# Graph attention layer: projecting the next group's edges before the current group's sums

## The diff under test

TensorE now does the one-hot transposes and the edge projections of group g + 1 in slot g, behind the first q half of g and ahead of its second half and of the sum products (`ahead_of`); those of group 0 stand ahead of the loop. The zeroing of the sum banks moves behind the second q half, and the transposition of the scores from the start of one slot to the end of the slot before it (`turn`). On ScalarE the copy to `hot_t` is that of g + 1 (`turned_of`), the one-hot matrices are built two groups ahead, and the copy `hot1` stands before that. On VectorE the block sum moves from the start of the slot to behind the first half of the scores. The last turn of the loop is written out, so that nothing is fetched past the end; the initial counts of `s_edge` and a wait on `s_jointd` are adapted.

```diff
@@ slots, stages @@
-            with eng.Fori(1, PAIRS) as i:
+            with eng.Fori(1, PAIRS - 1) as i:
                 for s in range(8):
                     slot(i, s)
+            for s in range(8):
+                slot(PAIRS - 1, s)
...
+            turn = c if s % 4 == 0 and not (early and s < 4) and not (last and s >= 4) else None
@@ SyncE @@
-                        sp.wait_ge(s_jointd, 16)
+                        sp.wait_ge(s_jointd, 64)
@@ VectorE, slot1 @@
                 if soft is not None:
                     ends_of(soft, i, s)
-                if e is not None:
-                    evac_of(e)
...
-                        dve.wait_ge(s_edge[j], 1 + g + 1)
+                        dve.wait_ge(s_edge[j], 2 + g + 1)
...
                 if g is not None:
                     half(0)
+                if e is not None:
+                    evac_of(e)
                 if n is not None:
@@ ScalarE, slot1 @@
-                if g is not None:
-                    act.wait_ge(s_hott, g + 1)
-                    if not (type(i) is int and i == 0 and s < 2):
-                        act.wait_ge(s_q[1], g - 1)
-                    act.sem_inc(s_hop_act, 1)
-                    S_.activation(hot_t[:, p, :, :], bank(0).bitcast(bf16).rearrange("p (s e) -> p s e", s=G), ACT.Copy).then_inc(s_hotc, 1)
...
-                if g is not None:
-                    hot_of(g + 1, (s + 1) % 8)
+                if g is not None and not (type(i) is int and g + 1 >= NG):
+                    turned_of(g + 1, 1 - p, type(i) is int and i == 0 and s < 1)
                 if n is not None:
...
                     S_.activation(hot1[:, p, :, :], hot[:, (s + 8 - LAG) % 8, :, :], ACT.Copy).then_inc(s_conv, 1)
+                if g is not None and not (type(i) is int and g + 2 >= NG):
+                    if n is not None:
+                        act.wait_ge(s_conv, n + 1)
+                    hot_of(g + 2, (s + 2) % 8)
...
+            def turned_of(n, p, early=False):
+                act.wait_ge(s_hott, n + 1)
+                if not early:
+                    act.wait_ge(s_q[1], n - 1)
+                act.sem_inc(s_hop_act, 1)
+                S_.activation(hot_t[:, p, :, :], bank(0).bitcast(bf16).rearrange("p (s e) -> p s e", s=G), ACT.Copy).then_inc(s_hotc, 1)
@@ TensorE @@
-                pe.sem_inc(s_edge[k], 1)
+                pe.sem_inc(s_edge[k], 2)
@@ TensorE, slot1 @@
-                if soft is not None:
-                    (transposition of the scores of chunk soft)
                 if g is not None:
                     blocks = load_blocks(pe, G * g)
-                    (transposes of g into bank 0, edge projections of g into banks 1 and 2)
+                if g is not None:
+                    pe.wait_ge(s_hotc, g + 1)
+                    q_half(0)
...
-                if g is not None:
-                    pe.wait_ge(s_hotc, g + 1)
-                    q_half(0)
-                if n is not None:
-                    pe.wait_ge(s_evac, 1 + n)
-                    (zeroing of banks 4 to 6)
+                if g is not None and not (type(i) is int and g + 1 >= NG):
+                    ahead_of(g + 1, (s + 1) % 8, 4 * i + (s + 1) // 2)
...
                 if g is not None:
                     q_half(1)
+                if turn is not None:
+                    (transposition of the scores of chunk turn)
                 if n is not None:
+                    pe.wait_ge(s_evac, 1 + n)
+                    (zeroing of banks 4 to 6)
...
+            def ahead_of(n, s, half):
+                pe.wait_ge(s_hotr, n + 1)
+                if not (type(n) is int and n == 0):
+                    pe.wait_ge(s_hotc, n)
+                for m in range(G):
+                    ins = T_.transpose(bank(0).bitcast(bf16)[:, m * P:(m + 1) * P], hot[:, s, m, :], identb[:, :])
+                ins.then_inc(s_hott, 1)
+                pe.wait_ge(s_attr1[s % 2], 16 * G * half + 16 * G)
+                for j in range(2):
+                    pe.wait_ge(s_kve[j], 1 + n)
+                    for m in range(HALF):
+                        ins = T_.matmul(bank(1 + j)[:, m * F:(m + 1) * F], attr_g[:, s % 2, HALF * j + m, :], we_s[:, :], start=True, stop=True)
+                    ins.then_inc(s_edge[j], 1)
+
+            ahead_of(0, 0, 0)
```

More of the change, by code:

```diff
@@ L518, in stages @@
             soft = c if s % 4 == 1 and not (early and s < 4) and not (last and s > 4) else None
+            turn = c if s % 4 == 0 and not (early and s < 4) and not (last and s >= 4) else None
             late = c if s % 4 == 2 and not (early and s < 4) and not (last and s > 4) else None
-            return None if last else g, n, e, soft, late
+            return None if last else g, n, e, turn, soft, late
         block = ctx.enter_context(nc.Block())
@@ L1118, in slot1 @@
             def slot1(i, s, last=False):
-                g, n, e, soft, late = stages(i, s, last)
+                g, n, e, turn, soft, late = stages(i, s, last)
                 k, p = s % 4, s % 2
@@ L1416, in slot1 @@
                     S_.activation(ex_row, diff, ACT.Exp, scale=float(C) ** -0.5).then_inc(s_exp, 1)
+            def turned_of(n, p, early=False):
[4 more added lines that the diff above has]
+                S_.activation(hot_t[:, p, :, :], bank(0).bitcast(bf16).rearrange("p (s e) -> p s e", s=G), ACT.Copy).then_inc(s_hotc, 1)
             act.wait_ge(s_x1d, 16)
             hot_of(0, 0)
+            turned_of(0, 0, early=True)
+            hot_of(1, 1)
             slots(act, slot1)
@@ L1625, in slot1 @@
             def slot1(i, s, last=False):
-                g, n, e, soft, late = stages(i, s, last)
+                g, n, e, turn, soft, late = stages(i, s, last)
                 p = s % 2
-                if soft is not None:
[L1630 to L1633, removed]
+                first = type(i) is int and i == 0
                 if g is not None:
                     blocks = load_blocks(pe, G * g)
[L1636 to L1655, removed]
                 def q_half(j):
@@ L1668, in slot1 @@
                     q_half(0)
-                if n is not None:
-                    pe.wait_ge(s_evac, 1 + n)
-                    for r in range(3):
-                        T_.matmul(bank(4 + r)[:, 0:SLOTS * SLOT], zeros[:, 0:P], zeros[:, 0:SLOTS * SLOT], start=True, stop=True)
+                if soft is not None:
+                    pe.wait_ge(s_ends, soft + 1)
+                    pe.sem_inc(s_hop_pe, 1)
+                    T_.transpose(aside[0:1, P:2 * P], peak_f[:, P - 1:P], ident[:, :])
+                    T_.transpose(aside[0:1, 2 * P:3 * P], peak_b[:, 0:1], ident[:, :]).then_inc(s_endt, 1)
+                if late is not None:
+                    pe.wait_ge(s_exp, late + 1)
+                    T_.transpose(aside[:, 0:P], ex_row, ident[:, :]).then_inc(s_ext, 1)
+                if g is not None and not (type(i) is int and g + 1 >= NG):
+                    ahead_of(g + 1, (s + 1) % 8, 4 * i + (s + 1) // 2)
                 if soft is not None:
@@ L1680, in slot1 @@
                     q_half(1)
+                if turn is not None:
+                    pe.wait_ge(s_score, CHUNK // G * turn + CHUNK // G)
+                    if not (first and s < 8):
+                        pe.wait_ge(s_scaled, turn)
+                    T_.transpose(aside[:, 0:P], score[:, (s // 4 + 1) % 2, :, :].rearrange("p h v -> p (h v)"), ident[:, :]).then_inc(s_turned, 1)
                 if n is not None:
-                    if type(i) is int and i == 0 and s == LAG:
+                    pe.wait_ge(s_evac, 1 + n)
+                    for r in range(3):
+                        T_.matmul(bank(4 + r)[:, 0:SLOTS * SLOT], zeros[:, 0:P], zeros[:, 0:SLOTS * SLOT], start=True, stop=True)
+                    if first and s == LAG:
                         pe.wait_ge(s_offr, 16)
```

## What the kernel has to compute

```python
h = relu(layernorm(x))
q, k, v = h @ Wq + bq, h @ Wk + bk, h @ Wv + bv          # (n, 4 heads, 32)
e  = (edge_attr @ We).reshape(-1, H, C)
kj, vj = k[src] + e, v[src] + e
alpha  = einsum('ehc,ehc->eh', q[dst], kj) / sqrt(C)
ex     = exp(alpha - segment_max(alpha, dst)[dst])
denom  = segment_sum(ex, dst)
agg    = segment_sum(vj * (ex / denom[dst])[:, :, None], dst)
out    = agg.reshape(n, HID) + (h @ Wskip + bskip)
x      = x + out + gelu(gelu(out @ W1 + b1) @ W2 + b2)
```

## The kernel as it stood

| | before |
|---|---|
| time, median of three runs (lowest, highest) | 2255.89 us (2234.29, 2281.31) |
| the profiled execution: its own time, its span | 2227.78 us, 2226.0 us |
| busy: PE, DVE, ACT, POOL | 82%, 77%, 51%, 40% |
| granted TensorE clock, mean of the span | 0.842 |
| chain that ended last, by engine | PE 54%, DVE 20%, ACT 12%, issue 10% |
| idle of DVE before L1103, all 104 block sums | 188.8 us, 186.5 of it ended by PE L1696 |

### One profiled run, no edit

The page is one execution under the profiler, slowest core; times in us unless marked ns, Lnnn a source line. Parts: engine busy times, 40 slices in busy tenths (PEclk is TensorE's granted clock), DMA queues, the critical chain, the costliest instruction groups (busy, mean ns, idle before and its releaser), DMA issues.

```text
span 2226.0 us, 48951 instructions
## 1 busy us (share of the span) xinstructions
PE 1826.3 (82%) x13780; PEld 1625.4 (73%) x13781; DVE 1725.1 (77%) x3915; ACT 1132.5 (51%) x2551; POOL 881.6 (40%) x914
## 2 busy tenths in 40 slices
PE   1477999999999997788887888877887778878777
PEld 0367999999999995466776676666776666766654
DVE  7978999999999984357767777777777777777744
ACT  2334666666666665545545544555545455554522
POOL 2340000000000000677666667666676676766300
PEclk6678999999999998758767888878888788887865
DMA  2223111111111111543333333333333333333221
GB/s 75 56 54 25 38 38 38 38 38 38 38 38 37 37 37 52 173 120 106 103 96 103 104 98 108 108 102 106 99 107 108 99 109 99 107 109 98 67 67 29
DMA packets 163815, 172.41 MB, mean 77 GB/s; under 512 B 39150, under 2 KB 133224, under 8 KB 163718
## 3 DMA queue, kind: packets, MB, share of 16 engines
q0 software_dynamic: 42592, 114.12, 17.9%
q1 hardware_dynamic: 117092, 55.48, 10.0%
q10 hardware_dynamic: 4034, 1.84, 0.3%
HBM read 148.60 MB, written 23.52 MB: 77 GB/s over the span
## 4 chain that ended last, share of the span: by engine, by line
PE 54%; DVE 20%; ACT 12%; issue 10%; DMA 2%; SPq 1%; DVEq 1%; POOL 0%; ACTq 0%; POOLq 0%
PE acc L1696 16%; PE acc L1508 12%; PE acc L1488 10%; PE acc L1646 6%; ACT arena L1268 5%; DVE attic L1157 4%; DVE arena L1132 4%; ACT arena L1372 3%; DVE arena L1133 3%; DVE xs L1141 2%; PE acc L1640 2%; PE aside L1516 1%; ACT xs L1409 1%; DMA attic<-in_edge_attr 1%; PE acc L1586 1%
## 5 line engine op out<-in xcount | busy, mean ns | idle before, releaser
L748 POOL DMA_INDIRECT arena<-kv_d,arena x832 | 820.5, 986 | 1088.1 <-DMA kv_d<-arena 719.2
L1508 PE MATMUL acc<-arena 128*128 128x100 f32 x3200 | 397.2, 279 | 35.7 <-DVE arena L908 24.8
L1508 PEld LDWEIGHTS acc<-arena 128*128 128x128 f32 x3200 | 384.8, 197 | 37.5 <-issue 35.9
L908 DVE TENSOR_SCALAR arena<-iotas,arena 128x100 f32<-128x100 f32 x1600 | 409.4, 332 | 0.0
L1696 PE MATMUL acc<-attic,xs 128*128 128x132 f32 x1664 | 351.1, 395 | 57.4 <-DVE attic L1157 56.0
L1696 PEld LDWEIGHTS acc<-attic,xs 128*128 128x128 f32 x1664 | 326.1, 297 | 71.0 <-issue 70.6
L1662 PE MATMUL acc<-qs,arena 128*128 x2496 | 273.8, 237 | 90.6 <-DVE xs L1141 90.6
L1257 ACT ACTIVATE arena<-acc 128x400 f32<-128x400 f32 x400 | 179.7, 501 | 317.1 <-PE acc L1508 312.5
L1662 PEld LDWEIGHTS acc<-qs,arena 128*128 128x128 bf16 x2496 | 210.7, 100 | 170.6 <-issue 124.9
L1386 ACT ACTIVATE arena<-acc 128x1024 bf16<-128x1024 bf16 x104 | 106.5, 1024 | 424.4 <-PE acc L1640 412.2
L1488 PE MATMUL acc<-hs,arena 128*128 128x128 f32 x2500 | 320.2, 280 | 0.0
(11 more groups left out here) (286 smaller groups left out, 1611.9 us busy)
## 6 DMA issues: line engine op xcount, KB each, us to landing
arena<-kv_d,arena POOLq DMA_INDIRECT x832
attic<-attr_d SPq DMA_DIRECT2D x832, 16.0 KB
attic<-in_edge_attr SPq DMA_DIRECT2D x100, 128.0 KB, 2.2
attr_d<-arena SPq DMA_DIRECT2D x100, 128.0 KB
hs<-joint_d SPq DMA_DIRECT2D x260, 0.1 KB
kv_d<-arena SPq DMA_DIRECT2D x6, 512.0 KB, 2.9
x_d<-xs SPq DMA_DIRECT2D x1, 1792.0 KB, 6.8
skip_d<-hs ACTq DMA_DIRECT2D x1, 1792.0 KB, 7.5
```

What stands on the lines that cost most here:

```text
L748: pool.indirect_dma_start(out=kv_src[:, k, m, :, :].rearrange("p t f -> p (t f)"), out_offset=None, in_=kv_d, in_offset=bass.IndirectOffse ...
L908: ins = V_.tensor_scalar(key_hot[:, r, m, :], iotas[:, 1:KEYS + 1], key_ring[:, k, v:v + 1], wgt_ring[:, k, v:v + 1], ALU.is_equal, ALU.mult)
L1508: ins = T_.matmul(bank(2 * r + m // HALF)[:, m % HALF * KEYS:(m % HALF + 1) * KEYS], low_hot[:, r, m, :], key_hot[:, r, m, :], start=True, ...
```

## On the chip

Change in run time: -7.2%.

The changed kernel takes 2078.80 us (median of four runs, 2073.51 to 2097.71) against 2248.11 us before (four runs, 2234.29 to 2281.31): ratio 0.9281, 95% interval 0.9185 to 0.9377. The profiled execution took 2083.46 us (span 2081.6), against 2227.78 before.

The account below looks back on a forecast made before the run. GpSimd's gathers were to set the pace, bringing a group from 11.5 to about 10.4 us; 104 groups save about 110 us, reduced to about 100, so the median of 2256 falls to 2155 us, between 2105 and 2235.

Parts of the forecast that it names:

- one chain: Second layer's edge loop: sum products, transposes, projections, adds and message close round by round; about 3.6 us a group would go.
- 10.4 us a group by GpSimd: Second layer's edge loop: GpSimd's eight gathers set the pace after the change, bringing a group from 11.5 to about 10.4 us.
- the sum: Second layer's edge loop: 104 groups, each down from 11.5 to about 10.4 us, save about 110 us of the profiled 2228.
- the first slots and the chunk boundaries: Edge loop: a few microseconds left out of the saving, which became about 100 us.
- The way to the slower side: Edge loop: granted clock sinks from 0.84 to 0.65, TensorE takes 11.9 us a group, about 2300 us; over 2% slower at 0.05.

## Looking back

### Why the direction was right and the size was not

The kernel became 169 us faster (2248.11 to 2078.80 us). The forecast was a gain of 100 us, to 2155, and the time lies below its range of 2105 to 2235.

**Main cause.** Before, one chain closed in every group: message on VectorE, sum products on TensorE, then transposes and edge projections of the next group, then VectorE's adds and products up to the next message. It took 11.5 us a group, and GpSimd waited 1.4 us of that for VectorE. With the next group's projections ahead of the sums, and the block sum behind VectorE's adds, the chain is broken: VectorE's idle time ahead of the block sum fell from 100.4 us to 2.1 in the same 700 us, and GpSimd gathers without a wait. Its eight gathers, 8 x (0.986 + 0.305) us, are the 10.3 us that a group now takes. That GpSimd sets this pace was tested: with four of eight gathers left out the changed kernel fell from 0.928 to 0.867 of the kernel before (1962.6 us, 8.99 us a group), while the kernel before with the same cut lost 1.6% and its loop ran at 11.50 us a group, against 11.55 in its own profiled execution. This part of the prediction, 10.4 us a group by GpSimd, was right.

**The step that failed** is the sum: "a group comes down from 11.5 to about 10.4 us, and 104 groups save about 110 us", cut to 100 for the first slots and the chunk boundaries. The pace in it was right: once the ring of four groups was full, the gathers of the other 100 groups took 1147.6 us before and 1031.9 after, 115.7 less, 1.16 us a group where the sum had 1.1. But the kernel ends behind VectorE, not behind GpSimd, and the sum put nothing for the end of the ring. Before, VectorE had the adds of three gathered groups still before it when GpSimd started its last gather, and started the last of them 32.6 us later; after, GpSimd is the late one, and it is 6.0 us: another 26.6. And the 10 us that I took off for first slots and boundaries had no row behind them. So the loop gave 115.7 + 26.6 = 142.3 us where the forecast had 100.

The rest of the 144.4 us between the two profiled executions lies at the two ends of the loop, and there it nearly cancels. The 33rd gather, the first that needs a place in the ring freed, came 14.9 us later after the change, behind a dense stage whose granted clock was 0.50 in place of 0.96. The change does not touch that stage, and the low clock there is not bound to the changed kernel: with half of the gathers left out it was 0.50 in the kernel before and 0.92 in the changed one. From VectorE's last add to the end it took 90.3 us in place of 107.3, 17.0 less; of these, 11.3 lie behind the last block sum, in code that the change does not touch, at 0.84 in place of 0.56, and 5.7 ahead of it, at 0.78 in place of 0.64. None of this is shown to be the change's; that the two ends cancel is luck.

The remaining 25 us to the timed 169 come from the baseline: the profiled execution of the kernel before, 2227.78 us, lay 20.3 below the median of its four timed runs and below all of them (2234.29 to 2281.31), that of the kernel after, 2083.46, lay 4.7 above its median (2073.51 to 2097.71). Without the slowest of its four runs, 2281.31, the kernel before has a median of 2240.32, and the gain is 161.5 us. The forecast took a gain worked out from the profiled execution off the timed median of 2256. With the profiled gain of 144.4 us it would have said about 2111, just inside its range; the sum and the baseline together put the time outside.

**What the prediction did not see** is that neither part of the change carries the gain alone. It named the later block sum beside TensorE's new order, but priced neither by itself. With the new order but the block sum still first, the kernel took 2236.45 us against 2260.22 of the kernel before on the same chip, a ratio of 0.982, where the full change has 0.928: VectorE's adds then stand behind the sums and the block sum, the banks for the next projections come free late, and TensorE waits for them 1.6 us a group ahead of its sums. TensorE's granted clock was lower there as well, 0.73 against 0.82, and how much of the loss that is, no run tells. With the old order and only the block sum moved, it took 2424.37 us, 7% slower: the block sum had stood in time in which TensorE made the projections that VectorE needs next, and moved it lengthens the chain, so that VectorE's adds waited 2.7 us a group for the projections (4.3 us in 61 groups before). The clock, 0.70, may have its share there too. I expected the first of these, the new order with the block sum first, to keep most of the gain, and that was wrong too: a wait that fits into an engine's spare time was counted as free although another engine's next step hung on what comes behind it.

**The way to the slower side**, a granted clock that sinks to 0.65, did not come: from 1100 to 1900 us it was 0.81 to 0.82 after and 0.81 to 0.84 before.

What stays open: with half of its gathers the kernel before was 1.6% faster (ratio 0.975 to 0.993), though its loop ran at the pace that the profiled execution of the kernel before had; no run told what that is. And that GpSimd's issuing of the gathers sets the pace, and not the transfers, rests on the duration of a gather, which stayed the same with half of the rows moved.

### What to carry to other kernels

When a change breaks a chain, name the next limit and take its pace, but count the gain at the engine that ends the kernel: if a producer that ran ahead becomes the limit, the buffered groups that used to be left at the end go as well. An order on one engine and the order on the engine that frees its buffers belong together: follow each moved step to the buffer that it waits for, and see what stands ahead of the step that frees it. And compare a forecast with the same kind of baseline, the timed median or the profiled execution, not a mix.

### What the runs showed of the hardware that was not expected

A gather on GpSimd takes 0.947 us at the median of the kernel after, but some take up to 1.64. From 1200 to 1900 us of that kernel, each of the 54 gathers that started 0.4 to 1.02 us after the start of VectorE's message (L1160, 1.25 us) ended 0.81 to 0.83 us after the end of that message; the 13 that started within 0.03 us of its start took 0.94 to 0.95. Three such pairs of the timeline of the kernel after, GpSimd first, then VectorE:

```profile
1509.98 1.47 POOL L751 DMA_INDIRECT arena<-kv_d,arena  x1 [0.30 <-issue]
...
1521.86 1.64 POOL L751 DMA_INDIRECT arena<-kv_d,arena  x1 [0.31 <-issue]
...
1531.31 1.55 POOL L751 DMA_INDIRECT arena<-kv_d,arena  x1 [0.30 <-issue]
```

```profile
1509.38 1.25 DVE L1160 TENSOR_TENSOR attic<-arena,hs 128x1056 f32<-128x1056 f32 x1
...
1521.43 1.25 DVE L1160 TENSOR_TENSOR attic<-arena,hs 128x1056 f32<-128x1056 f32 x1
...
1530.79 1.25 DVE L1160 TENSOR_TENSOR attic<-arena,hs 128x1056 f32<-128x1056 f32 x1
```

The messages end at 1510.63, 1522.68 and 1532.04, the gathers at 1511.45, 1523.50 and 1532.86: 0.82 us later each time, however early the gather began. So such a gather stands until the message is done. The mean of all gathers, 0.986 us, is 0.039 above the median, 0.3 us a group of eight, in the engine that now sets the pace. The message multiplies two operands that both lie in SBUF; the adds and products (L1133, L1142) and the block sum read one from PSUM, and the reductions read one operand. The gather reads its row numbers from SBUF. The Trainium skill, "SBUF — State Buffer", section "Who interferes with whom", says that a VectorE instruction with two SBUF inputs contends with a GpSimd instruction that reads SBUF. It also calls the ports that the two share an exclusive lock and says that issue order decides who blocks. The trace agrees, with the 0.82 us; for the 13 gathers that began within 0.03 us of the message it does not tell which of the two had the ports. The same section says that a probe did not show a tensor_tensor stalling a DMA of GpSimd; here one holds an indirect DMA, and the measurement decides. No run tried the message in another form.
